# Attention and a quantized feed-forward block: another order of the window's end, and the quantizer spread over three engines

### Which function is being tuned?

```python
# x: (16, 2048, 1024); keys and values: 4096 x 1024; w1: 4096 x 1024; w2: 1024 x 4096
x = _layernorm(x + attn(x, keys, values))          # first half of the kernel
def ffn(x):                                         # second half
    h = bit_linear(x, w1)                           # act_quant(x) @ weight_quant(w1).T
    h = depthwise_conv1d(h)                         # 3 taps over the tokens, one filter per hidden channel
    h = silu(h)
    return bit_linear(h, w2)
def act_quant(x):
    scale = 127.0 / clip(max(abs(x), axis=-1), 1e-05)     # one scale per token
    return clip(round(x * scale), -128, 127) / scale
x = _layernorm(x + ffn(x))
```

### Which lines change?

Four things are different. The second product for the second 128 tokens gets PSUM banks of its own: its first half of the columns goes to the third bank of `pA` and runs within the octets, its second half goes to `pC` in one block after the last octet; for this the conv chunks use three PSUM slots in place of four. The silu and maximum of a group are no longer emitted with the group's last conv chunk but held back, to the start of the next octet or, for the second group, until after both tails. In the quantizer the multiplication by the scale goes from DVE to POOL, and the conversion to integer from ACT to DVE, with two buffers. `Srow` has one buffer in place of two.

```diff
-    mslots = [(pB, 0), (pB, 512), (pA, 1024), (pA, 1536)]
+    mslots = [(pB, 0), (pB, 512), (pA, 1536)]
...
-        s_i = hc % 4
+        s_i = hc % 3
...
         if hc % gsz == gsz - 1:
-            (silu on ACT and reduce_max on DVE)
+            st["pend_silu"].append((w, hc // gsz))
...
-        O("vector", lambda v, sl=sl: v.tensor_tensor(
+        O("gpsimd", lambda g, sl=sl: g.tensor_tensor(
             hc_buf[:, sl], hc_buf[:, sl], S2_sb[:], ALU.mult),
...
         O("vector", lambda v, sl=sl: v.tensor_scalar(
             hc_buf[:, sl], hc_buf[:, sl], MAGIC, MAGIC, ALU.add, ALU.subtract),
...
-        O("scalar", lambda s, sl=sl: s.activation(
-            i32tr[:], hc_buf[:, sl], AF.Identity, bias=cqc[:]),
+        O("vector", lambda v, sl=sl, i2=i2: v.tensor_scalar(
+            i32tr[:, i2], hc_buf[:, sl], CQ, None, ALU.add),
+            W(st["i32ac"][k % 2], sc.cur("ve")), "ve")
         O("scalar", lambda s, sl=sl, i2=i2: s.activation(
             hq_sb[:, sl], i32tr[:, i2], AF.Identity, bias=m256c[:]),
...
+    def emit_mm4_octet(w, ks, hq_cnt, mm4_done):
+        (tokens 0 to 127, both halves of the columns, into pA banks 0 and 1, as before)
+        for k in ks:
+            O("tensor", lambda t, k=k, is_stop=is_stop: t.matmul(
+                pA[:, 1024:1024 + dw],
+                hq_sb[:, k * TW + 128: k * TW + 256],
+                W2T[:, k * D: k * D + dw], ...
+    def emit_mm4_c1n1(w, mm4_done):
+        for k in range(h32):
+            w0 = W(lastB["pC"] if k == 0 else None)
+            O("tensor", lambda t, k=k, is_stop=is_stop: t.matmul(
+                pC[:, 0:dw],
+                hq_sb[:, k * TW + 128: k * TW + 256],
+                W2T[:, k * D + dw: k * D + 2 * dw], ...
...
         for ks in octets:
+            flush_silu()
             for k in ks:
-                emit_quant_chunk(w, k, s2_ok, dbg_ok, hq_cnt)
+                emit_quant_chunk(w, k, s2_ok, dbg_ok, hq_cnt, hc_last)
             if w + 1 < nW:
                 for hc in ks:
                     emit_conv_chunk(w + 1, hc)
-            emit_mm4_block(w, 0, ks, hq_cnt, mm4_done)
+            emit_mm4_octet(w, ks, hq_cnt, mm4_done)
...
-        emit_tail_c(w, 0, yld, rh2_ok, mm4_done)
+        emit_mm4_c1n1(w, mm4_done)
+        emit_tail_c0(w, yld, rh2_ok, mm4_done)
         (load of y_win for tokens 128 to 255)
-        emit_mm4_block(w, 1, list(range(h32)), hq_cnt, mm4_done)
-        emit_tail_c(w, 1, yld, rh2_ok, mm4_done)
+        emit_tail_c1(w, yld, rh2_ok, mm4_done)
+        flush_silu()
         if w + 2 < nW:
             win_loads[w + 2] = emit_win_loads(w + 2)
             s_oks[w + 2] = emit_sprep(w + 2)
```

More of the change, by code:

```diff
@@ L656, in build_core @@
     y_win = sbuf("y_win", [128, D], F32)
-    Srow = [sbuf(f"Srow{i}", [1, TW + 2], F32) for i in range(2)]
+    Srow_b = sbuf("Srow_b", [1, TW + 2], F32)
+    Srow = [Srow_b, Srow_b]
     S_sb = [sbuf(f"S_sb{i}", [128, TW + 2], F32) for i in range(2)]
@@ L664, in build_core @@
     mg = sbuf("mg", [128, 2 * TW], F32)
-    i32tr = sbuf("i32tr", [128, nqg * TW], I32)
+    i32tr = sbuf("i32tr", [128, 2 * TW], I32)
     hq_sb = sbuf("hq_sb", [128, h32 * TW], BF16)
@@ L683, in build_core @@
                                "row2", "ywin", "bsml_ac",
-                               "Srow0", "Srow1", "S0", "S1",
+                               "Srow0", "Srow1", "S0", "S1", "pA2",
                                "mslot0", "mslot1", "mslot2", "mslot3")}
@@ L725, in emit_sprep @@
                              in_=ry_sc[0:1, sr0:sr0 + srcols]),
-                 W(lastB[f"Srow{wb}"], last["ry"]), f"qrl{wb}", 16)
+                 W(lastB["Srow0"], lastB["Srow1"], last["ry"]), f"qrl{wb}", 16)
         O("vector", lambda v, sr0=sr0, srcols=srcols, sdst=sdst, wb=wb:
@@ L754, in build_core @@
     octets = [list(range(o, min(o + 8, h32))) for o in range(0, h32, 8)]
-    st = {"hq_prev": None, "dbg_gate": None}
+    st = {"hq_prev": None, "dbg_gate": None, "pend_silu": [], "i32ac": [None, None]}
     def emit_conv_chunk(w, hc):
@@ L806, in emit_conv_chunk @@
             W(c2_ok, c3_ok,
-              st["hq_prev"][hc] if st["hq_prev"] is not None else None,
+              st["hc_last"][hc] if st["hc_last"] is not None else None,
               st["dbg_gate"] if w == 1 else None,
@@ L812, in emit_conv_chunk, with emit_silu_group @@
         if hc % gsz == gsz - 1:
[L813 to L823, removed]
+            st["pend_silu"].append((w, hc // gsz))
+    def emit_silu_group(w, gq):
+        hc = gq * gsz + gsz - 1
+        O("scalar", lambda s, hc=hc: s.activation(
+            hc_buf[:, (hc - gsz + 1) * TW:(hc + 1) * TW],
+            hc_buf[:, (hc - gsz + 1) * TW:(hc + 1) * TW], AF.Silu),
+            W(sc.cur("gp"), sc.cur("ac")), "ac")
+        O("vector", lambda v, hc=hc, gq=gq: v.reduce_max(
+            mg[:, gq * TW:(gq + 1) * TW],
+            hc_buf[:, (hc - gsz + 1) * TW:(hc + 1) * TW]
+            .rearrange("p (c t) -> p t c", c=gsz),
+            axis=AX.X, apply_absolute_value=True),
+            W(sc.cur("ac"), sc.cur("ve")), "ve")
     def emit_finals(w):
@@ L879, in emit_finals, with emit_quant_chunk @@
         return s2_ok, rh2_ok, dbg_ok
-    def emit_quant_chunk(w, k, s2_ok, dbg_ok, hq_cnt):
+    def emit_quant_chunk(w, k, s2_ok, dbg_ok, hq_cnt, hc_last):
         sl = slice(k * TW, (k + 1) * TW)
-        O("vector", lambda v, sl=sl: v.tensor_tensor(
+        i2 = slice((k % 2) * TW, (k % 2) * TW + TW)
+        O("gpsimd", lambda g, sl=sl: g.tensor_tensor(
             hc_buf[:, sl], hc_buf[:, sl], S2_sb[:], ALU.mult),
-            W(s2_ok, dbg_ok if k == 0 else None, sc.cur("ve")), "ve")
+            W(s2_ok, dbg_ok if k == 0 else None, sc.cur("gp")), "gp")
         O("vector", lambda v, sl=sl: v.tensor_scalar(
             hc_buf[:, sl], hc_buf[:, sl], MAGIC, MAGIC, ALU.add, ALU.subtract),
-            W(sc.cur("ve")), "ve")
-        O("scalar", lambda s, sl=sl: s.activation(
-            i32tr[:], hc_buf[:, sl], AF.Identity, bias=cqc[:]),
[L891 to L894, removed]
+            W(sc.cur("gp"), sc.cur("ve")), "ve")
+        O("vector", lambda v, sl=sl, i2=i2: v.tensor_scalar(
+            i32tr[:, i2], hc_buf[:, sl], CQ, None, ALU.add),
+            W(st["i32ac"][k % 2], sc.cur("ve")), "ve")
+        hc_last[k] = sc.cur("ve")
+        O("scalar", lambda s, sl=sl, i2=i2: s.activation(
+            hq_sb[:, sl], i32tr[:, i2], AF.Identity, bias=m256c[:]),
+            W(lastB["hq"] if k == 0 else None, consts_ok,
+              sc.cur("ve"), sc.cur("ac")), "ac")
+        st["i32ac"][k % 2] = sc.cur("ac")
         hq_cnt[k] = sc.cur("ac")
-    def emit_mm4_block(w, c, ks, hq_cnt, mm4_done):
+    def emit_mm4_octet(w, ks, hq_cnt, mm4_done):
         for k in ks:
@@ L903, in emit_mm4_block @@
                 is_stop = k == h32 - 1
-                O("tensor", lambda t, c=c, n=n, k=k, is_stop=is_stop: t.matmul(
+                O("tensor", lambda t, n=n, k=k, is_stop=is_stop: t.matmul(
                     pA[:, 512 * n:512 * n + dw],
-                    hq_sb[:, k * TW + 128 * c: k * TW + 128 * (c + 1)],
+                    hq_sb[:, k * TW: k * TW + 128],
                     W2T[:, k * D + dw * n: k * D + dw * (n + 1)],
@@ L910, in emit_mm4_block, with emit_ln2_store @@
                 if is_stop:
[L911 to L923, removed]
+                    mm4_done[(0, n)] = sc.cur("pe")
+        for k in ks:
+            w0 = W(lastB["pA2"] if k == 0 else None)
+            is_stop = k == h32 - 1
+            O("tensor", lambda t, k=k, is_stop=is_stop: t.matmul(
+                pA[:, 1024:1024 + dw],
+                hq_sb[:, k * TW + 128: k * TW + 256],
+                W2T[:, k * D: k * D + dw],
+                start=(k == 0), stop=is_stop),
+                w0, "pe" if is_stop else None)
+            if is_stop:
+                mm4_done[(1, 0)] = sc.cur("pe")
+    def emit_mm4_c1n1(w, mm4_done):
+        if ndh < 2:
+            return
+        for k in range(h32):
+            w0 = W(lastB["pC"] if k == 0 else None)
+            is_stop = k == h32 - 1
+            O("tensor", lambda t, k=k, is_stop=is_stop: t.matmul(
+                pC[:, 0:dw],
+                hq_sb[:, k * TW + 128: k * TW + 256],
+                W2T[:, k * D + dw: k * D + 2 * dw],
+                start=(k == 0), stop=is_stop),
+                w0, "pe" if is_stop else None)
+            if is_stop:
+                mm4_done[(1, 1)] = sc.cur("pe")
+    def emit_ln2_store(w, c):
         for bb in range(nbn):
@@ L927, in emit_tail_c @@
                 y_win[:, 512 * bb:512 * bb + min(512, D)]),
-                W(z2_ok, sc.cur("ve")), "ve")
+                W(sc.cur("ve")), "ve")
         O("vector", lambda v: v.bn_aggr(bsml[:, 4:6], bnst2[:, 0:6 * nbn]),
@@ L949, in emit_tail_c, with emit_tail_c0, emit_tail_c1, flush_silu @@
         lastB["ywin"] = sc.cur("qo")
+    def emit_tail_c0(w, yld, rh2_ok, mm4_done):
+        for n in range(ndh):
```

(39 more changed lines are left out.)

### Where does the old version spend its time?

The page is one execution under the profiler, slowest core; times in us unless marked ns, Lnnn a source line. Parts: engine busy times, 40 slices in busy tenths (PEclk is TensorE's granted clock), DMA queues, the critical chain, the costliest instruction groups (busy, mean ns, idle before and its releaser), DMA issues.

```text
span 4630.1 us, 53047 instructions; the slowest of 8 cores (4611.2 to 4630.1 us)
## 1 busy us (share of the span) xinstructions
PE 2570.5 (56%) x14308; PEld 1452.7 (31%) x14308; DVE 2190.5 (47%) x4767; ACT 1539.4 (33%) x2798; POOL 532.3 (11%) x817
## 2 busy tenths in 40 slices
PE   3467677677776777435444454454544455445454
PEld 2233344444444444223222222222322222222231
DVE  2354455554555554245445444544544544454454
ACT  0111111111111111036345444544644544554463
POOL 1111100000000000011111111111111111111110
PEclk9777778888888888766666676666666667666667
DMA  6633222222222221310000000000000000000000
GB/s 102 144 98 96 87 63 68 65 61 61 61 61 64 80 69 47 122 56 1 23 23 1 23 23 10 14 23 23 1 23 23 1 23 23 10 14 23 23 1 32
DMA packets 174248, 204.92 MB, mean 44 GB/s; under 512 B 111456, under 2 KB 127872, under 8 KB 172928
## 3 DMA queue, kind: packets, MB, share of 16 engines
q1 hardware_dynamic: 144752, 117.61, 8.4%
q0 software_dynamic: 29200, 83.90, 7.1%
HBM read 159.52 MB, written 58.74 MB: 47 GB/s over the span
## 4 chain that ended last, share of the span: by engine, by line
DVE 35%; PE 27%; ACT 15%; issue 11%; DMA 7%; another core or an unknown queue 2%; DVEq 2%; POOL 1%; ACTq 1%; SPq 0%; POOLq 0%
PE pA L556 10%; ACT ca L784 6%; PE pA L904 6%; DVE ca L796 5%; DVE mg L818 5%; PE pB L493 5%; DVE hc_buf L883 5%; DVE htr L778 4%; DVE hc_buf L886 3%; ACT hc_buf L814 3%; ACT i32tr L889 2%; DMA wtmp<-w 2%; DVEq L86 2%; ACT hq_sb L892 2%
## 5 line engine op out<-in xcount | busy, mean ns | idle before, releaser
L767 PE MATMUL pB<-yqTw,W1T 128*128 128x258 bf16 x2048 | 382.0, 356 | 795.2 <-DVE htr L778 795.0
L493 PE MATMUL pB<-xT_sb,KT 128*128 128x256 bf16 x4096 | 596.4, 295 | 159.3 <-ACT g_sb L502 158.3
L904 PE MATMUL pA<-W2T,hq_sb 128*128 128x512 bf16 x2048 | 500.1, 403 | 283.9 <-DVE y_win L915 260.5
L803 POOL TENSOR_TENSOR hc_buf<-ca 128x256 f32<-128x256 f32 x512 | 374.0, 730 | 2318.5 <-DVE ca L796 2265.3
L796 DVE SCALAR_TENSOR_TENSOR ca<-htr,cwb_sb,ca 128x256 f32<-128x256 f32 x512 | 248.2, 485 | 615.5 <-ACT ca L784 615.5
L767 PEld LDWEIGHTS pB<-yqTw,W1T 128*128 128x128 bf16 x2048 | 239.8, 122 | 931.6 <-issue 851.2
L493 PEld LDWEIGHTS pB<-xT_sb,KT 128*128 128x128 bf16 x4096 | 393.3, 104 | 276.2 <-issue 175.7
L556 PE MATMUL pA<-V_sb,g_sb 128*128 128x512 bf16 x2048 | 477.8, 398 | 0.0
L784 ACT ACTIVATE ca<-htr,cwb_sb 128x256 f32<-128x256 f32 x512 | 306.4, 598 | 414.1 <-DVE htr L778 411.9
L889 ACT ACTIVATE i32tr<-hc_buf,cqc 128x256 int32<-128x256 f32 x512 | 259.9, 508 | 487.0 <-DVE hc_buf L886 445.2
L502 ACT ACTIVATE g_sb<-pB 128x256 bf16<-128x256 f32 x512 | 195.1, 384 | 677.8 <-PE pB L493 673.3
(11 more groups left out here) (112 smaller groups left out, 2057.5 us busy)
## 6 DMA issues: line engine op xcount, KB each, us to landing
wtmp<-w POOLq DMA_DIRECT2D x256, 256.0 KB, 3.1
x_sb<-x SPq DMA_DIRECT2D x16, 1024.0 KB, 7.5
y_sc<-y_sb SPq DMA_DIRECT2D x16, 1024.0 KB, 5.0
y_win<-y_sc SPq DMA_DIRECT2D x32, 512.0 KB, 3.3
out<-y_win SPq DMA_DIRECT2D x32, 512.0 KB, 2.7
kbt<-k POOLq DMA_DIRECT2D x32, 256.0 KB, 4.0
V_sb<-v POOLq DMA_DIRECT2D x1, 8192.0 KB, 56.4
yqT_sc<-yqT_sb SPq DMA_DIRECT2D x32, 256.0 KB, 2.6
```

Of the source, the lines that this page charges most:

```text
L493: O("tensor", lambda t, ss=ss, j=j, lo=lo, hi=hi: t.matmul(pB[:, lo:hi], KT[:, j * S + 128 * ss: j * S + 128 * (ss + 1)], xT_sb[:, j * TA: ...
L767: r = t.matmul(mp[:, lo:hi], W1T[:, j * H + 128 * hc: j * H + 128 * (hc + 1)], yqTw[wb][:, j * (TW + 2):(j + 1) * (TW + 2)], start=(j == 0 ...
L803: O("gpsimd", lambda g, hc=hc: g.tensor_tensor(hc_buf[:, hc * TW:(hc + 1) * TW], ca[hc % 2][:], ca3[hc % 2][:], ALU.add), W(c2_ok, c3_ok, ...
L904: O("tensor", lambda t, c=c, n=n, k=k, is_stop=is_stop: t.matmul(pA[:, 512 * n:512 * n + dw], hq_sb[:, k * TW + 128 * c: k * TW + 128 * (c ...
```

### What were the times without the change?

| what | before |
|---|---|
| time, median of 2 runs (lowest to highest) | 4671.41 us (4650.44 to 4692.38) |
| the profiled execution: its time, its span | 4631.64 us, 4630.1 us |
| busy share of the span: PE, DVE, ACT, POOL | 56%, 47%, 33%, 11% |
| one window, 3070.8 to 3237.4 us: length, busy PE, DVE, ACT, POOL | 166.6 us; 80.0, 79.1, 77.9, 23.4 us |
| a quant stretch, 3168.6 to 3178.8 us: length, busy DVE, ACT | 10.2 us; 6.1, 8.0 us |
| the conv stretch behind it, 3178.8 to 3194.2 us: length, busy PE, DVE, ACT, POOL | 15.4 us; 8.4, 6.9, 8.9, 5.1 us |
| mean of one: L803 POOL, L883 DVE, L886 DVE, L889 ACT, L892 ACT | 732, 425, 315, 508, 507 ns |
| median from issue to landing: load of `y_win`, store of `out` | 3.3 us, 2.7 us |

### What was expected?

No engine is full; each window is a chain over ACT, DVE and PE, with stages one behind the other at its end. About 14 us over 15 windows plus some 8 us at the last, 220 us, gives 4450 us, range 4380 to 4570.

### Did it help?

The kernel now needs 3.6% less time.

| what | before | after |
|---|---|---|
| time, median of all runs (lowest to highest) | 4644.47 us (4624.79 to 4727.09), 10 runs | 4465.84 us (4453.74 to 4543.55), 11 runs |
| ratio after to before, 95% interval | | 0.9639 (0.9601 to 0.9677) |
| span of the profiled execution | 4630.1 us | 4454.1 us |
| one window, start of finals to start of finals, mean of 15 | 165.0 us | 153.9 us |
| last window, start of finals to the end of the span | 76.3 us | 74.3 us |

The account below looks back on a forecast made before the run.

Parts of the forecast that it names:

- The window's end: From the second group's silu to the next finals: 42.4 us before, about 32 us after, removing about 11 us per window.
- The stretch behind the first silu: Quant stretch after the first silu: gains about 4 us, since POOL scales while DVE takes the maximum.
- The other quant stretches: Remaining quant stretches, 10.2 us each: no change, plus or minus 1 us; ACT's 8.0 us falls, DVE roundings overlapping POOL take 0.62 us.
- The last window: The last of the 16 windows: a gain of some 8 us, against about 14 us in each of the other 15.
- The way to a slower kernel, 4720 us: POOL and DVE exclude each other in all quant stretches, POOL slowed under the maximum: each octet loses about 4 us; slower 0.05.

### Why was the prediction right, and which of its terms was not?

**The main cause.** The kernel became 3.6% faster (ratio 0.9639, interval 0.9601 to 0.9677) because a window's end, from the last conv chunk to the next finals, fell from 43.5 to 32.1 us. Silu and maximum of the second group were moved behind the two tails, and the second product no longer waits for the first tail. With silu and maximum put back alone a window takes 161.0 us in place of 153.9 (165.0 before), with the old banks put back alone 158.2, and with the old quantizer put back alone 153.1. So the order holds about 7 us of the 11, the banks about 4, and the quantizer earns nothing.

**The window's end: right, 11 us forecast and 11.4 measured.** I added up a new chain of about 32 us: first tail, store and reload of `y_win`, second tail, silu, maximum, row preparation. It is 32.1 us, in that order. Two waits left the chain: 16.03 us of PE for the second 128 tokens, and a load of 4.72 us behind the second tail. In their place stand the store and reload (2.61 + 3.33 us), which had run under PE's block, and most of the first tail. What I had wrong is which part matters more: in words I gave the banks as the reason and had the late silu only in the order of the terms, but the order holds the larger share. Silu and maximum are no shorter now. Late, they no longer hold up the store, the reload and the second tail, and they fill the time of the load; early, they put 11.8 us before the first tail.

**The stretch behind the first silu: right, 4 us forecast and 3.5 measured (10.7 to 7.2 us).** POOL does its eight scalings while ACT and DVE are at silu and maximum, and DVE's roundings and conversions then take 0.29 us each.

**The other quant stretches: this term was wrong.** I expected nothing, plus or minus 1 us, since ACT's work falls and a rounding beside POOL takes 0.62 us. That single reading was right in kind but priced too low: there are now two such DVE instructions per chunk, and in such a stretch POOL is beside 7 of the 16, which take 0.77 us each. Over all stretches the rounding takes 0.475 us on average, the conversion 0.433, against 0.315 for the old rounding, and DVE's busy time in an ordinary stretch rises from 6.5 to 8.5 us. That POOL's nearness is the cause was shown by emitting its scalings an octet ahead: all but the first roundings took 0.29 us, and such a stretch fell from 12.4 to 7.9 us. Two stretches went from 10.8 to 12.4 us and the one behind the finals from 10.4 to 11.2 (first scaling to first tap on ACT): 0.8 + 2 x 1.6 = 4.0 us a window lost. With the old quantizer put back alone a window is 0.7 us shorter on the profiled core, so what the stretch behind the first silu earns is spent in these three. A table load of 1.28 us on ACT, which stood ahead of the first silu, now stands ahead of the second, in the window's end, whose 32.1 us include it; that gives 1.3 us back in the middle of the window. In the window looked at the parts give 11.4 + 3.5 + 1.3 - 4.0 = 12.2 us, its length fell by 11.9, and the mean of 15 windows by 11.1, where I had forecast 14 (my own terms, 11 and 4, make 15).

**The last window: 8 us forecast, 2.0 measured** (76.3 to 74.3 us). Without conv the four quant stretches lie end to end and became 2.2 us longer (47.0 to 49.2 us from the finals to the product's last octet); with the old quantizer put back alone the last window takes 72.3 us, 2.0 less. What follows saves only 4.2 us (29.3 to 25.1). From the first tail's start to the second's it is 13.0 us in place of 15.5, because the store and reload take most of the time that PE's block leaves free. The other 1.7 us are PE's: the 16 matmuls of the last octet for the first 128 tokens took 3.6 us in place of 5.3, at a granted clock of 1.00 in place of 0.68 (all at 2.4 GHz, where before a part ran at 1.2); PE had stood idle 1.1 us ahead of them, and 4.6 us in the kernel before.

**The way to a slower kernel, 4720 us, did not come.** It needed POOL and DVE to exclude each other in all quant stretches and POOL to be slowed under the maximum as well. The first happened in three of four, for the roundings and conversions, at 0.8 to 1.6 us in place of some 4; under the maximum neither was slowed by more than 0.05 us (eight scalings in 6.82 us there, 6.80 beside the roundings; the maximum 7.05 us beside POOL, 7.00 without).

**Sum.** 15 x 11.1 us = 167 us and 2 us at the end against my 220; the measured ratio gives 168 us. The two terms that carried the sign were sized rightly; the missing 50 us are the quant stretches and the last window. That the time itself, 4450 us forecast and 4465.84 measured, came so close is in part luck: I started from 4671.41 us, the median of two runs, and the median of ten is 4644.47, so a start 27 us too high made up for half of a gain 52 us too large.

### What carries over to other kernels?

Where engines run in program order, look at the seam between two iterations as one chain, and ask of each long instruction in it whether it must stand there: one that nothing needs until the chain's end belongs behind the stores, reloads and waits, where its time covers the next loads. Work taken from a busy engine was worth nothing here, because the receiving engine then held up the first one; read the duration of the same instruction with and without the neighbour at work before moving it.

### What did the runs show of the hardware that was not expected?

POOL's elementwise work holds up some DVE instructions and others not at all, and POOL itself paid next to nothing in the changed kernel. Beside a POOL multiplication of two SBUF tiles, a DVE tensor-scalar on f32 in SBUF took 0.77 us in place of 0.29, a scalar-tensor-tensor with two SBUF inputs took 0.69 in place of 0.485 (median, with the scalings an octet ahead), and the maximum kept its 7.0 us. Beside a POOL add of two SBUF tiles, the tensor-tensor that reads one input from PSUM kept its 0.427 us. Eight POOL multiplications took 6.80 us beside these roundings and 6.82 us beside the maximum. When the multiplications were moved from beside the roundings to beside the conv steps, all but the first roundings of a stretch fell to 0.29 us and the conv steps rose from 1.94 to 2.14 us, so only part of the loss came back (150.1 us a window in place of 153.9).

The Trainium skill, "SBUF — State Buffer", section "Who interferes with whom", says that a DVE instruction in a two-port mode (a tensor-scalar can be one) or with two inputs in SBUF contends with GpSimd, which is POOL, when that reads SBUF; that in a two-port mode whichever comes first holds the shared ports for its whole instruction and the other waits; that a DVE instruction outside these modes with at most one input in SBUF doesn't contend; and that a tensor-reduce on this chip never does. The four cases above agree with it. How two streams of instructions share the ports is what the runs add: here the wait fell on DVE each time, and one DVE instruction got through per POOL multiplication, 0.87 us apart.
